# Attention outputs turned into ScalarE's banks, normalised by GpSimd, and one weight buffer less kept through the attention stage

**Trace summary.** One profiled execution on the slowest core, in us unless ns is written; L12 is line 12 of the kernel. 1 busy time (PEld: TensorE's weight loads), 2 busy tenths in 40 slices (PEclk: granted clock), 3 DMA queues, 4 the chain that ended last, 5 costly groups with the idle time before them and its releaser, 6 DMA issues. The chain is left out here.

```text
span 1659.0 us, 25131 instructions
## 1 busy us (share of the span) xinstructions
PE 1544.4 (93%) x8340; PEld 931.6 (56%) x8340; DVE 1019.5 (61%) x1887; ACT 961.1 (58%) x1816; POOL 411.5 (25%) x753
## 2 busy tenths in 40 slices
PE   5999999999999999999968999999999999999997
PEld 2333333333333333333326877888888888888885
DVE  7899999999999999999823233333332323333322
ACT  2788888888888888888852232333333333333332
POOL 4254444444544444444230001010000101010100
PEclk9999999999999999999988999999999999999999
DMA  4445545546556565565326758666676666666640
GB/s 148 149 156 174 182 143 187 178 140 212 168 200 206 162 212 184 166 212 171 108 77 245 293 193 290 207 211 208 184 235 188 206 213 208 210 209 184 215 142 26
DMA packets 156942, 306.92 MB, mean 185 GB/s; under 512 B 12240, under 2 KB 49104, under 8 KB 156048
## 3 DMA queue, kind: packets, MB, share of 16 engines
q1 hardware_dynamic: 151536, 288.21, 54.1%
q0 software_dynamic: 5280, 17.11, 2.6%
HBM read 202.18 MB, written 50.92 MB: 153 GB/s over the span
## 5 line engine op out<-in xcount | busy, mean ns | idle before, releaser
L1144 DVE TENSOR_REDUCE maxes<-v_bank 128x1 f32<-128x512 f32 x1024 | 647.0, 679 | 48.2 <-PE v_bank L880 45.8
L702 ACT ACTIVATE probs<-a_bank 128x512 f32<-128x512 f32 x1024 | 550.2, 612 | 123.8 <-PE a_bank L893 122.8
L880 PE MATMUL v_bank<-kst,qst 64*128 64x512 f32 x1024 | 406.3, 478 | 13.6 <-DMA qst<-pad_row 8.9
L893 PE MATMUL a_bank<-qst,kst 64*128 64x512 f32 x1024 | 396.8, 463 | 9.7 <-ACT probs L702 9.4
L893 PEld LDWEIGHTS a_bank<-qst,kst 64*128 64x128 f32 x1024 | 169.2, 184 | 311.6 <-ACT probs L702 210.2
L907 PE MATMUL o_bank<-probs,vt 128*32 128x512 f32 x2048 | 273.6, 605 | 51.3 <-ACT o_sb L786 50.7
L814 ACT ACTIVATE half_h<-v_bank 128x512 f32<-128x512 f32 x132 | 79.2, 600 | 380.0 <-PE v_bank L1035 333.8
L1294 DVE TENSOR_TENSOR leaky<-v_bank,half_h 128x512 f32<-128x512 f32 x132 | 91.3, 692 | 335.4 <-ACT half_h L814 335.4
L1056 PE MATMUL a_bank<-w_buf,act_t 128*128 128x512 f32 x864 | 223.4, 397 | 0.0
L679 POOL DMA_INDIRECT out<-rows_in x33 | 34.7, 1051 | 748.0 <-DVE rows_in L1318 742.6
L1035 PE MATMUL v_bank<-f_even,w_buf 128*128 128x512 f32 x768 | 189.3, 396 | 0.0
(11 more groups left out here) (122 smaller groups left out, 1480.7 us busy)
## 6 DMA issues: line engine op xcount, KB each, us to landing
w_buf<-up_t SPq DMA_DIRECT2D x120, 512.0 KB, 4.2
w_buf<-down_t SPq DMA_DIRECT2D x120, 512.0 KB, 4.2
kst<-kparts SPq DMA_DIRECT2D x96, 256.0 KB, 5.1
qst<-qparts SPq DMA_DIRECT2D x96, 256.0 KB
up_t<-w_parts SPq DMA_DIRECT2D x32, 512.0 KB, 2.9
down_t<-w_parts SPq DMA_DIRECT2D x32, 512.0 KB, 4.4
w_buf<-up_t SPq DMA_DIRECT2D x6, 2048.0 KB, 11.4
w_buf<-down_t SPq DMA_DIRECT2D x6, 2048.0 KB, 10.3
```

The lines of the kernel that those rows point to most:

```text
L702: nc.scalar.activation(probs[:, q % 4, j, :], a_slot(it, s, j)[0][:, :], ACT.Exp, scale=SCALE).then_inc(a_read, 1)
L880: nc.tensor.matmul(bank[:, :], qst[top:top + HALF, slot, hp, c * P:(c + 1) * P], kst[top:top + HALF, slot, hp, :], start=True, stop=True). ...
L893: nc.tensor.matmul(bank[:, :], kst[top:top + HALF, slot, hp, c * P:(c + 1) * P], qst[top:top + HALF, slot, hp, :], start=True, stop=True). ...
L1144: nc.vector.reduce_max(maxes[:, score_slot(r, s), n:n + 1], v_slot(it, s, j)[0][:, :], AX.X).then_inc(v_read, 1)
```

**Starting point.**

| what | value |
|---|---|
| time, median of 3 (lowest to highest) | 1663.0 us (1661.28 to 1663.4) |
| the profiled execution | 1660.73 us, of which the profile's span is 1659.0 us |
| TensorE matmul busy | 1544.4 us, 93% |
| VectorE busy | 1019.5 us, 61% |
| ScalarE busy | 961.1 us, 58% |
| GpSimd busy | 411.5 us, 25% |

**Reference program.**

```python
# x, ctx: (32, 128, 512) float32; w_router (2, 512), w_fc (2, 2048, 512), w_proj (2, 512, 2048)
x = x + xattn(layernorm(x), ctx, ctx)
x = x + ffn(layernorm(x), w_router, w_fc, w_proj)

def xattn(q, k, v):              # 8 heads over the 128 rows: 16 rows a head
    qh, kh, vh = (t.reshape(b * 8, 16, 512) for t in (q, k, v))
    qk = einsum('bdm,bdn->bmn', qh, kh) / sqrt(16)
    return einsum('bmn,bcn->bcm', softmax(qk, -1), vh).reshape(b, 128, 512)

def ffn(x, w_router, w_fc, w_proj):   # x: 4096 tokens
    probs = softmax(x @ w_router.T); top = argmax(probs); weight = max(probs)
    h = x @ w_fc[e].T;  a = square(where(h >= 0, h, 0.5 * h));  out_e = a @ w_proj[e].T
    return out of the top expert, times weight
```

**Change tried.**

`o_bank` is copied out in the middle of the exponentials of quarters 3 and 7, and no longer ahead of those of quarters 4 and 0. The transposed outputs go to `a_bank`s at the end of quarters 0 and 4 (before: to `v_bank`s, at the end of 0 and 6). ScalarE copies the 17 values of each head there (16 outputs and the sum) to `o_raw`, VectorE takes the reciprocals of the sums from `o_raw`, and GpSimd multiplies. The rounding of the weights goes from ScalarE to GpSimd. The rings of banks go on from step to step, since their entries in a step no longer divide by the number of banks. `w_buf1` is no longer kept through the attention stage: the first down chunk is loaded behind the first rows, at the start of the expert stage.

```diff
         single_base = keep("single_base", [1, 1], I32)
-        w_buf = [keep("w_buf0", [P, NE * NCH * 2 * KC * P], F32R), keep("w_buf1", [P, NE * NCH * 2 * KC * P], F32R)]
+        w_buf = [keep("w_buf0", [P, NE * NCH * 2 * KC * P], F32R)]
...
         o_norm = sb("o_norm", [P, NCH, D], F32)
-        rsum = sb("rsum", [P, NCH, GH], F32)
+        o_raw = sb("o_raw", [P, NG, NCH, GH, DH + 1], F32)
+        rsum = sb("rsum", [P, NG, NCH, GH], F32)
         row = sb("row", [P, RING, ROW], F32)
...
-        w_buf.append(sb2("w_buf2", [P, NE * NCH * 2 * KC * P], F32R))
+        w_buf += [sb2("w_buf1", [P, NE * NCH * 2 * KC * P], F32R), sb2("w_buf2", [P, NE * NCH * 2 * KC * P], F32R)]
         rows_in = sb2("rows_in", [P, SINGLES + 2 * PER, ROW], F32)
...
         rsum_done = [sem("rsum_done0"), sem("rsum_done1")]
+        norm_done = [sem("norm_done0"), sem("norm_done1")]
...
         MORE = NCH
-        V_ORDER = [(s, j) for s in range(NQ) for j in range(NCH + (s in (0, 2, 4, 6)))]
-        A_ORDER = [(s, j) for s in range(NQ) for j in range(GH + (s in (1, 3, 5, 6)))]
+        V_ORDER = [(s, j) for s in range(NQ) for j in range(NCH + (s in (2, 4)))]
+        A_ORDER = [(s, j) for s in range(NQ) for j in range(GH + (s in (0, 1, 3, 4, 5, 6)))]
...
         def v_exists(it, s, j):
-            return has(score_unit(it, s, j)[0]) if j < MORE else has(it + {0: -1, 2: -1, 4: 1, 6: 0}[s])
+            return has(score_unit(it, s, j)[0]) if j < MORE else has(it + {2: -1, 4: 1}[s])
         def a_exists(it, s, j):
-            return has(quad(it, s)[0]) if j < MORE else has(it + {1: 0, 3: 0, 5: 3, 6: -1}[s])
+            return has(quad(it, s)[0]) if j < MORE else has(it + {0: -1, 1: 0, 3: 0, 4: 0, 5: 3, 6: -1}[s])
...
             n = V_ORDER.index((s, j))
-            return v_bank[n % len(v_bank)], filled(V_ORDER, v_exists, it, n - len(v_bank) + 1)
+            return v_bank[(it * len(V_ORDER) + n) % len(v_bank)], filled(V_ORDER, v_exists, it, n - len(v_bank) + 1)
...
             n = A_ORDER.index((s, j))
-            return a_bank[n % len(a_bank)], filled(A_ORDER, a_exists, it, n - len(a_bank) + 1)
+            return a_bank[(it * len(A_ORDER) + n) % len(a_bank)], filled(A_ORDER, a_exists, it, n - len(a_bank) + 1)
...
             n = item % 3
-            eng.wait_ge(chunk_loaded[n], 16 * ((PIECES if n < 2 else NE) + item // 3 * NE))
+            eng.wait_ge(chunk_loaded[n], 16 * ((PIECES if n == 0 else NE) + item // 3 * NE))
...
                     store_weights(it, 1)
-                if EARLY <= it < EARLY + 2 * PIECES:
+                if EARLY <= it < EARLY + PIECES:
                     n = it - EARLY
-                    sp.wait_ge(w_stored[n // PIECES], 16 * it)
-                    e, k = n // NCH % NE, n % NCH
-                    if n < PIECES:
-                        sp.dma_start(up_chunk(w_buf[0])[:, e, k, :, :, :].rearrange("p w k n -> p (w k n)").bitcast(F32),
-                                     up_t[e, k]).then_inc(chunk_loaded[0], 16)
-                    else:
-                        sp.dma_start(down_chunk(w_buf[1])[:, e, :, k, :].bitcast(F32),
-                                     down_t[e, 0][:, :, k, :]).then_inc(chunk_loaded[1], 16)
+                    sp.wait_ge(w_stored[0], 16 * it)
+                    e, k = n // NCH, n % NCH
+                    sp.dma_start(up_chunk(w_buf[0])[:, e, k, :, :, :].rearrange("p w k n -> p (w k n)").bitcast(F32),
+                                 up_t[e, k]).then_inc(chunk_loaded[0], 16)
...
             load_rows(0, 1, SINGLES - 1, base + P, rows_loaded[0])
+            for e in range(NE):
+                load_down_chunk(0, e)
             for e in range(NE):
...
+                pool.wait_ge(a_read, a_through(it, 2 * w + 1, MORE))
+                wait(pool, w_stored[w], 16 * it)
+                pool.tensor_copy(w_parts[w][:, HI, :, :], w_raw[w][:, :, :]).then_inc(w_rounded[w], 1)
                 pool.wait_ge(w_rounded[w], it + 1)
-                wait(pool, w_stored[w], 16 * it)
                 pool.tensor_tensor(w_parts[w][:, LO, :, :], w_raw[w][:, :, :], w_parts[w][:, HI, :, :].bitcast(F32),
                                    ALU.subtract).then_inc(w_split[w], 1)
+            def normalise(b, g):
+                pool.wait_ge(rsum_done[g], b + 1)
+                if g == 0 and b > 0:
+                    pool.wait_ge(v_filled, v_through(b, 2, MORE))
+                pool.tensor_tensor(
+                    o_norm[:, :, g * GH * DH:(g + 1) * GH * DH].rearrange("p j (h r) -> p j h r", h=GH),
+                    o_raw[:, g, :, :, 0:DH], rsum[:, g, :, :].unsqueeze(3).to_broadcast([P, NCH, GH, DH]),
+                    ALU.mult).then_inc(norm_done[g], 1)
...
                                        ALU.mult).then_inc(bias1_done, 1)
+                if has(it - 1):
+                    normalise(it - 1, 1)
                 if has(it):
...
                                        ALU.subtract).then_inc(q_lo_done, 1)
+                if has(it):
+                    normalise(it, 0)
                 if has(it + 1):
...
-            def exps(it, s):
+            def exps(it, s, heads):
...
                     return
-                for j in range(GH):
+                for j in heads:
                     sc.wait_ge(a_filled, a_through(it, s, j))
...
                 for s in range(NQ):
+                    exps(it, s, range(GH // 2))
+                    if s % NCH == NCH - 1 and has(it):
+                        o_evac(it, s // NCH)
+                    exps(it, s, range(GH // 2, GH))
                     if s == 0 and has(it - 1):
-                        o_evac(it - 1, 1)
+                        take_turned(it, s, it - 1, 1)
                     if s == 4 and has(it):
-                        o_evac(it, 0)
-                    exps(it, s)
+                        take_turned(it, s, it, 0)
                     if (s == 1 or s == 3) and has(it):
...
                         queries(it, b)
-                    if (s == 2 or s == 5) and has(it):
-                        round_weights(it, {2: 1, 5: 3}[s])
                     if s == 2 and has(b):
...
-            def round_weights(it, s):
-                w = s // 2
-                sc.wait_ge(a_read, a_through(it, s, MORE))
-                wait(sc, w_stored[w], 16 * it)
-                nc.scalar.activation(w_parts[w][:, HI, :, :], w_raw[w][:, :, :], ACT.Copy).then_inc(w_rounded[w], 1)
+            def take_turned(it, s, b, g):
+                sc.wait_ge(a_filled, a_through(it, s, MORE))
+                wait(sc, norm_done[g], b)
+                nc.scalar.activation(
+                    o_raw[:, g, :, :, :],
+                    a_slot(it, s, MORE)[0][:, :].rearrange("p (j h r) -> p j h r", j=NCH, h=GH)[:, :, :, 0:DH + 1],
+                    ACT.Copy).then_inc(a_read, 1)
...
                 if not isinstance(b, int) or b > 0:
-                    sc.wait_ge(v_filled, v_through(b, 0, MORE) if g else v_through(b - 1, 6, MORE))
+                    sc.wait_ge(a_filled, a_through(b, 0, MORE) if g else a_through(b - 1, 4, MORE))
                 nc.scalar.activation(o_sb[:, g, :], o_bank[:, :], ACT.Copy).then_inc(o_moved[g], 1)
...
                     transposed(c_in, bank, a_filled)
+                if s == 0 or s == 4:
+                    g = 1 if s == 0 else 0
+                    pe.wait_ge(o_moved[g], it + 1 - g)
+                    wait(pe, a_read, before)
+                    transposed(o_sb[:, g, :], bank, a_filled)
                 if s == 6:
...
                 wait(pe, v_read, before)
-                if s == 0:
-                    pe.wait_ge(o_moved[1], it)
-                    transposed(o_sb[:, 1, :], bank, v_filled)
                 if s == 2:
-                    pe.wait_ge(v_read, v_through(it, 0, MORE))
+                    pe.wait_ge(norm_done[0], it)
+                    pe.wait_ge(norm_done[1], it)
                     for k in range(NCH):
...
                                         ident[:, :]).then_inc(v_filled, 1)
-                if s == 6:
-                    pe.wait_ge(o_moved[0], it + 1)
-                    transposed(o_sb[:, 0, :], bank, v_filled)
...
-            def norm(it, s, b, g):
-                dve.wait_ge(v_filled, v_through(it, s, MORE))
-                got = v_slot(it, s, MORE)[0][:, :].rearrange("p (j h r) -> p j h r", j=NCH, h=GH)
-                nc.vector.reciprocal(rsum[:, :, :], got[:, :, :, DH]).then_inc(rsum_done[g], 1)
-                dve.wait_ge(rsum_done[g], b + 1)
-                nc.vector.tensor_tensor(
-                    o_norm[:, :, g * GH * DH:(g + 1) * GH * DH].rearrange("p j (h r) -> p j h r", h=GH),
-                    got[:, :, :, 0:DH], rsum[:, :, :].unsqueeze(3).to_broadcast([P, NCH, GH, DH]),
-                    ALU.mult).then_inc(v_read, 1)
+            def sums(it, s, b, g):
+                dve.wait_ge(a_read, a_through(it, s, MORE))
+                wait(dve, norm_done[g], b)
```

(9 more changed lines are left out.)

**Outcome.** The edit saved 1.4% of the run time.

The changed kernel takes 1639.55 us (median of 4 runs, 1637.42 to 1642.51), the kernel before 1662.63 us beside it. The ratio is 0.9862, with a 95% interval of 0.9848 to 0.9877: 23 us, or 1.4%, faster.

The account below looks back on a forecast made before the run. No one engine alone was taken to set the attention stage's pace, but several engines and hand-overs; 0.8 us less a step over 32 steps gives 26 us, less about 1 us once: 1637 us, range 1620 to 1656.

Parts of the forecast that it names:

- The wait of 1.6 us a step for the copy: Attention stage: TensorE's wait for ScalarE's copy of `o_bank` before a group's first product; most of 1.6 us a step should go.
- VectorE's floor: Attention stage: two products of 0.43 us fewer and cheaper reciprocals, some 0.9 us a step, bring VectorE's busy time to 22.9 us.
- ScalarE loses 0.5 us a step: Attention stage: ScalarE loses two roundings of 0.66 us and gains two copies of 272 columns, estimated at 0.4 us.
- GpSimd takes 3.9 us more and has room: Attention stage, each step: GpSimd gains two roundings and two products of 256 columns, reaching about 16 of 24 us.
- the account of busy time: Attention stage, before the change: a 25.3 us step with VectorE busy 23.8, TensorE 23.3, ScalarE 21.7, GpSimd 11.7; the rest hand-over.
- its way to a slower kernel: Attention stage: two more ScalarE bank fills and GpSimd's longer chain add 0.4 us a step, giving 1676 us; slower had chance 0.08.
- Step 0.8 us shorter, 26 us in 32 steps: Attention stage: steps fall from 25.3 us to 24.4 to 24.6 us, 26 us over 32 steps.
- floors of 22.9 and 23.3 us: Attention stage: busy time a step after the change, 22.9 us for VectorE and an unchanged 23.3 us for TensorE.
- About 1 us once for the longer last chain: End of attention stage: the last batch's outputs pass one engine more before being turned back, costing about 1 us once.
- nothing for the down chunk: Expert stage: loading the first down chunk there, two loads of about 8 us each behind which up products still run, costs nothing.

**Why the prediction was right, and for partly the wrong reason.**

The kernel went from 1662.6 to 1639.6 us, and 1637 us (1620 to 1656) was forecast. The main cause of the gain is the place of ScalarE's copy of `o_bank`: moved from ahead of the next quarter's exponentials into the middle of the ones before, with nothing else changed, it took the kernel to 1635.5 us, 26.0 us faster, and with everything but this move the kernel took 1679.3 us, slower than before (1661.5 us beside both). That the one accumulator bank was the hand-over to look at was right: in 240 us of the attention stage the products into it waited 15.4 us for the copy before, and 0.0 after.

Point by point (a step works on one batch entry and has eight quarters, in each of which TensorE makes one product into `o_bank`; ScalarE's banks are the ring of three `a_bank`s):

- *The wait of 1.6 us a step for the copy should mostly go, since the copy moves into time in which ScalarE waits for TensorE.* It went altogether, but it bought 0.87 us a step (25.46 to 24.59 us with the move alone): 1.16 us between the last product of each group and the one that had waited, of which 0.29 us came back in the quarters that follow. TensorE now waits elsewhere: its matmuls into ScalarE's banks wait 7.1 us in 240 for the exponentials, 2.2 before the change.
- *Two products less bring VectorE's floor down by 0.9 us a step, as one of the reasons for a shorter step.* This step of the forecast failed. VectorE was the fullest engine of the stage, with 93.8% of a stretch, and still not its limit: with the copy moved alone it did all its old work at 96.4% and the kernel was faster. With its products cut to a sixteenth as well the time was 1635.8 us, 0.3 us away; with 0.7 us a step of useless work added to the changed kernel it was 1641.3, 1.7 us away. The relief turned into waiting for TensorE's score tiles: 12.6 us in 240 with the products cut, 7.9 without.
- *ScalarE loses 0.5 us a step, GpSimd takes 3.9 us more and has room.* The copy of 272 columns was put at 0.4 us and takes 0.404. That GpSimd has room was right, and the transposes that need its output wait 0.0 us in 240; its rounding of 512 columns takes 0.613 us and not 1.3, for it was sized by a copy that also rearranges, so that it gets 2.5 us a step and not 3.9. But the account of busy time put the outputs' new route at nothing. With the move and the rounding undone, the route alone (with the weight buffer as changed) made the kernel 20.9 us slower (1682.4 against 1661.5 us), 0.53 us a step: 0.18 us where the transposed output moved from a bank of VectorE to one of ScalarE's, and 0.35 where a quarter got one that had none before, while the quarter that lost it was no shorter. The forecast had this as its way to a slower kernel, at 0.4 us a step. It is a real cost, and smaller once the copy has moved: 0.26 us a step (24.59 to 24.85 us, both with the rounding on ScalarE). The rounding taken off ScalarE gives back 0.21 (24.85 to 24.64 us).
- *Step 0.8 us shorter, 26 us in 32 steps.* It is 0.82 us shorter, by starts of products 22 steps apart, and the end came 23 us earlier. That this number came out is in part luck. The forecast went from floors of 22.9 and 23.3 us to a step of 24.4 to 24.6 us without a working that says what the copy and VectorE bring each. The runs split the 0.82 us in another way: 0.87 for the copy's place, nothing for VectorE, 0.26 lost by the route and 0.21 won by the rounding. Nor is 23.3 us a firm floor of TensorE: by the same reading it is busy for 23.9 us of each step after the change (97.15% of 24.64), with the same matmuls, since the ends of matmuls are modelled.
- *About 1 us once for the longer last chain, nothing for the down chunk.* In the last step TensorE waited 0.90 us for the normalised outputs before and 1.77 us after. From the first loads of the expert stage to the end it is 786.9 and 787.1 us. Both held.

The Trainium skill, in "Perfetto Trace Analysis", section "Identifying the Most-Contended Engine", has one improve the engine of highest occupancy first, with TensorE judged by the share of its peak rate that it reaches and by the busy time of its weight loads, and not by that of its matmuls. In the stretch of 100 us that is VectorE, at 93.8% against 37% of weight loads. Here the measurement differs: with work taken off VectorE and with work put on it the time moved by 0.3 and 1.7 us, and the 26 us lay elsewhere. The same page's section "Matmuls" says that independent groups of matmuls should go round through several PSUM banks, so that one is emptied while the next is filled. This case fits it: `o_bank` is the only bank that doesn't rotate, and the time at which it is emptied was worth 26 us. A second `o_bank` was not tried.

What stays open: the changed kernel and the one with the copy moved alone were timed beside different runs of before, and their intervals (0.9848 to 0.9877 and 0.9822 to 0.9854) overlap by a little. That the rest of the change costs some 4 us is thus likely and not shown; the profiled executions point the same way, with the expert stage begun at 848.6 and 844.9 us. It is shown for the route with the rounding on ScalarE: 1644.4 against 1635.5 us in the same comparison. And in the route, the turn in the ring of three banks, ScalarE's copy of 0.4 us and the rings' new numbering weren't tried apart, nor was the weight buffer alone. That the quarter which lost its output in VectorE's bank gained nothing, and that 1.3 us of roundings on ScalarE cost only 0.21 us a step, speak for the turn in the ring, but this is argued.

**What to carry to other kernels.**

Empty an accumulator in a single bank as soon as its last matmul is done, in program order too: look at what stands before that copy on its engine, and not only at how long it takes. Where several engines are 85 to 94% busy and pass small buffers round, the fullest one need not be the limit; load it with useless work, or take its work away, and see whether the time moves at all. Before a job is moved to an emptier engine, count which ring of buffers it takes a turn in: here taking VectorE's products away brought nothing, and their new route by itself cost 20.9 us.

**What the runs showed of the hardware.**

GpSimd rounded 512 contiguous columns in 613 ns, while its copy of 256 columns that brings a stride of four elements together takes 672 ns (647 before the change): less than half the time for a column. ScalarE took 404 ns to copy 272 columns out of a bank, 17 of every 32, against 598 ns for a copy of all 512.
